# A cross-attention and MX feed-forward kernel: the hidden activations are scaled as they leave PSUM, and ScalarE copies the turned chunk last

**Trace summary.** The page is one execution under the profiler, slowest core; times in us unless marked ns, Lnnn a source line. Parts: engine busy times, 40 slices in busy tenths (PEclk is TensorE's granted clock), DMA queues, the critical chain, the costliest instruction groups (busy, mean ns, idle before and its releaser), DMA issues.

```text
span 735.4 us, 22882 instructions
## 1 busy us (share of the span) xinstructions
PE 697.9 (95%) x8792; PEld 470.3 (64%) x8837; DVE 641.2 (87%) x1427; ACT 531.8 (72%) x887; POOL 433.8 (59%) x451
## 2 busy tenths in 40 slices
PE   8999999999999999999999999999999999999996
PEld 4888888888888888887544444444444444444442
DVE  5588999999999999998889989889798888888886
ACT  4455576776777776775687887878878778778785
POOL 5677797887778787778444435444344433443442
PEclk9999999999999999999999999999999999999999
DMA  6333222322331231210000000000000000000001
GB/s 190 103 104 102 66 81 90 104 103 74 102 97 52 89 114 49 74 60 3 1 1 34 25 29 16 30 16 29 16 29 15 30 15 30 29 15 30 16 30 44
DMA packets 20988, 39.28 MB, mean 53 GB/s; under 512 B 2320, under 2 KB 2448, under 8 KB 20880
## 3 DMA queue, kind: packets, MB, share of 16 engines
q1 hardware_dynamic: 20880, 37.82, 15.4%
HBM read 29.43 MB, written 8.39 MB: 51 GB/s over the span
## 4 chain that ended last, share of the span: by engine, by line
PE 63%; DVE 15%; issue 10%; ACT 8%; POOL 3%; DVEq 0%; ACTq 0%; POOLq 0%
PE s_ps L567 17%; PE o_ps L528 14%; PE o_ps L593 6%; DVE pT L1053 5%; PE s_ps L439 5%; PE s_ps L513 4%; PE s_ps L493 4%; PE s_ps L479 4%; DVE ctx L1059 3%; PE turn L579 2%; ACT qT L722 2%; PE turn L447 2%; ACT pT L709 2%; PE turn L458 2%; DVE pT L1098 1%
## 5 line engine op out<-in xcount | busy, mean ns | idle before, releaser
L856 POOL TENSOR_TENSOR qT<-pT,ctx 128x512 fp8e4<-128x512 f32 x128 | 151.8, 1186 | 214.9 <-DVE ctx L1088 213.4
L722 ACT ACTIVATE qT<-qT 128x512 bf16<-128x512 fp8e4 x128 | 144.2, 1127 | 0.0
L567 PE MATMUL s_ps<-gateT,hT 128*128 128x512 bf16 x492 | 129.4, 381 | 9.4 <-DVE pT L1053 7.7
L528 PE MATMUL o_ps<-vals,pT 128*128 128x33 f32 x1024 | 124.9, 277 | 8.4 <-issue 8.4
L729 ACT ACTIVATE kT<-turn 128x512 bf16<-128x512 bf16 x128 | 76.4, 597 | 76.0 <-PE turn L579 75.6
L567 PE MATMUL s_ps<-upT,hT 128*128 128x512 bf16 x501 | 130.0, 380 | 0.6
L593 PE MATMUL o_ps<-downT,kT 128*128 128x512 bf16 x500 | 129.6, 379 | 0.8 <-DVE pT L1098 0.2
L528 PEld LDWEIGHTS o_ps<-vals,pT 128*128 128x128 f32 x1024 | 119.7, 192 | 15.6 <-issue 11.6
L1053 DVE TENSOR_TENSOR pT<-pT,s_ps 128x512 f32<-128x512 f32 x128 | 87.5, 684 | 44.8 <-ACT pT L709 40.9
L567 PEld LDWEIGHTS s_ps<-gateT,hT 128*128 128x128 bf16 x512 | 47.0, 98 | 71.1 <-DVE pT L1053 11.9
L1059 DVE TENSOR_REDUCE ctx<-pT 128x16 f32<-128x512 f32 x128 | 87.8, 686 | 4.4
(11 more groups left out here) (100 smaller groups left out, 1251.1 us busy)
## 6 DMA issues: line engine op xcount, KB each, us to landing
x<-x_dram SPq DMA_DIRECT2D x32, 256.0 KB, 2.7
ctx<-ctx_dram SPq DMA_DIRECT2D x32, 256.0 KB, 2.9
out_dram<-pT SPq DMA_DIRECT2D x32, 256.0 KB, 2.0
wraw<-w_gate_dram SPq DMA_DIRECT2D x16, 256.0 KB, 3.7
wraw<-w_up_dram SPq DMA_DIRECT2D x16, 256.0 KB, 4.0
wraw<-w_down_dram SPq DMA_DIRECT2D x16, 256.0 KB, 4.5
ident<-identity_dram SPq DMA_DIRECT2D x1, 64.0 KB, 1.9
```

Of the source, the lines that this page charges most:

```text
L528: mm = nc.tensor.matmul(outputs[:, head // HO, head % HO, :], pT[:, (n * 2 + half) % HALVES, r, g, :], vals[:, u, head, :], start=True, st ...
L567: mm = nc.tensor.matmul(to[:, s, :], hT[:, tile, k * P:(k + 1) * P], w[:, k, cols], start=(k == 0), stop=(k == NK - 1))
L722: nc.scalar.activation(blocks_last(fzb[:, s, :]), fz8[:, c % 3, :].rearrange("p (b j) -> p j b", b=NB), ACT.Copy).then_inc(fzb_ready, 1)
L856: nc.gpsimd.tensor_tensor(fz8[:, c % 3, :].rearrange("p (b j) -> p b j", b=NB), inter[:, s, :].rearrange("p (b j) -> p b j", b=NB), finv[: ...
```

**Starting point.**

- median of 3 runs: 738.79 us (738.79 to 739.48)
- the profiled execution's own time: 737.48 us
- its span, first to last instruction: 735.4 us
- busy: PE, DVE, ACT, POOL: 697.9 (95%), 641.2 (87%), 531.8 (72%), 433.8 us (59%)
- mean granted TensorE clock: 0.991

**Reference program.**

```python
    def _L0_ffn_ref(x, w_gate, w_up, w_down):
        def _mx_linear(x, w):
            return jnp.einsum('bsh,oh->bso', _q_act(x), _q_w(w))
        gate = _mx_linear(x, w_gate)
        up = _mx_linear(x, w_up)
        inter = jax.nn.silu(gate) * up
        return _mx_linear(inter, w_down)
    x = x + _L0_xattn_ref(_layernorm(x, axis=-1), ctx_2048, ctx_2048)
    x = x + _L0_ffn_ref(_layernorm(x, axis=-1), L0_ffn_w_gate, L0_ffn_w_up, L0_ffn_w_down)
    return x
```

**Modification.** The clamp reads `zb` from a buffer whose rows of 16 have a pitch of 18 elements, 33 rows instead of 32 (the last is zero), and writes a dense `zc` of 528 elements. The unscaled `zc` is transposed. The factors are spread to 128 columns by ScalarE (`facs`), transposed by TensorE as a fifth piece into the weights' PSUM half, and copied to `facT` by ScalarE. VectorE then multiplies the transposed activations by `facT` while it brings them from PSUM to `hT`; ScalarE's `copy_hidden` is gone. `TURN_H` is 16, so that tiles 22 to 31 are turned in the chunk stage. In the chunk stage ScalarE's `copy_chunk` is the last of its slot.

```diff
-TURN_H = 17
+TURN_H = 16
...
-        zb = sb("zb", [P, 2, D], BF16)
-        hq = sb("hq", [P, 3, D], BF16)
+        zb = sb("zb", [P, 2, BLOCK + 1, NB + 2], BF16)
+        zc = sb("zc", [P, 2, BLOCK + 1, NB], BF16)
+        facs = sb("facs", [P, P // NB, NB], BF16)
+        facT = sb("facT", [P, P], BF16)
...
+        turnf = turnw[:, 0:P]
...
             def turn_hidden(n):
-                pe.wait_ge(hq_ready, n + 1)
+                pe.wait_ge(zb_clamped, n + 1)
                 wait(pe, th_free, n)
                 wait(pe, tw_free, turns_until(n + TURN_H))
                 for k in range(NK):
-                    mm = nc.tensor.transpose(turnh[:, k * P:(k + 1) * P],
-                                             hq[:, n % 3, k * P:(k + 1) * P], identb[:, :])
-                mm.then_inc(th_ready, 1)
+                    nc.tensor.transpose(turnh[:, k * P:(k + 1) * P],
+                                        zc[:, n % 2, k * P // NB:(k + 1) * P // NB, :].rearrange("p j b -> p (j b)"),
+                                        identb[:, :])
+                pe.wait_ge(facs_ready, n + 1)
+                nc.tensor.transpose(turnf, facs[:, :, :].rearrange("p j b -> p (j b)"),
+                                    identb[:, :]).then_inc(th_ready, 1)
...
-            def copy_hidden(n):
+            def spread_factors(n):
+                act.wait_ge(fac_ready, n + 1)
+                wait(act, th_ready, n)
+                nc.scalar.activation(facs[:, :, :],
+                                     fac_of[:, n % 4, :].unsqueeze(1).to_broadcast([P, P // NB, NB]),
+                                     ACT.Copy).then_inc(facs_ready, 1)
+
+            def copy_factors(n):
                 act.wait_ge(th_ready, n + 1)
...
-                nc.scalar.activation(hT[:, n, :], turnh, ACT.Copy).then_inc(th_free, 1)
+                wait(act, th_free, n)
+                nc.scalar.activation(facT[:, :], turnf, ACT.Copy).then_inc(facT_ready, 1)
...
-                   (TURN_H, copy_hidden), (SCORE, exponentials), at(W_TURN1, copy_weights, 1)],
-                  [(1, silu), (5, copy_chunk), (3, widen_chunk), (2, factor)],
+                   (TURN_H, copy_factors), (SCORE, exponentials), (SCALE_H, spread_factors), at(W_TURN1, copy_weights, 1)],
+                  [(1, silu), (3, widen_chunk), (2, factor), (5, copy_chunk)],
...
-                  late=[(1, HIDDEN, hidden), (3, WIDEN_H, widen), (4, TURN_H, copy_hidden)])
+                  late=[(1, HIDDEN, hidden), (3, WIDEN_H, widen), (3, TURN_H, copy_factors), (5, SCALE_H, spread_factors)])
...
             def clamp_hidden(n):
...
-                nc.vector.tensor_scalar(zb[:, n % 2, :], zb[:, n % 2, :], ACT_MAX, -ACT_MAX, ALU.min, ALU.max
-                                        ).then_inc(zb_clamped, 1)
+                wait(dve, th_ready, n - 1)
+                nc.vector.tensor_scalar(zc[:, n % 2, :, :], zb[:, n % 2, :, 0:NB], ACT_MAX, -ACT_MAX,
+                                        ALU.min, ALU.max).then_inc(zb_clamped, 1)
 
             def scale_hidden(n):
-                dve.wait_ge(zb_clamped, n + 1)
-                wait(dve, th_ready, n - 2)
-                nc.vector.tensor_tensor(blocks_last(hq[:, n % 3, :]), blocks_last(zb[:, n % 2, :]),
-                                        fac_of[:, n % 4, :].unsqueeze(1).to_broadcast([P, BLOCK, NB]),
-                                        ALU.mult).then_inc(hq_ready, 1)
+                dve.wait_ge(facT_ready, n + 1)
...
+                nc.vector.tensor_tensor(hT[:, n, :].rearrange("p (k c) -> p k c", k=NK),
+                                        turnh.rearrange("p (k c) -> p k c", k=NK),
+                                        facT[:, :].unsqueeze(1).to_broadcast([P, NK, P]), ALU.mult
+                                        ).then_inc(th_free, 1)
...
-                        (6, SCALE_H, clamp_hidden), (7, SCALE_H, scale_hidden)])
+                        (6, SCALE_H, clamp_hidden), (5, TURN_H, scale_hidden)])
```

More of the change, by code:

```diff
@@ L317, in layers @@
         zb_clamped = sem("zb_clamped")
-        hq_ready = sem("hq_ready")
+        facs_ready = sem("facs_ready")
+        facT_ready = sem("facT_ready")
         th_ready = sem("th_ready")
@@ L676, in widen @@
                 act.wait_ge(z_ready, n + 1)
-                wait(act, hq_ready, n - 1)
-                nc.scalar.activation(blocks_last(zb[:, n % 2, :]),
+                wait(act, zb_clamped, n - 1)
+                nc.scalar.activation(zb[:, n % 2, 0:BLOCK, 0:NB],
                                      z8[:, n % 2, :].rearrange("p (b j) -> p j b", b=NB), ACT.Copy
                                      ).then_inc(zb_ready, 1)
-            def copy_hidden(n):
-                act.wait_ge(th_ready, n + 1)
[L684 to L688, removed]
-                nc.scalar.activation(hT[:, n, :], turnh, ACT.Copy).then_inc(th_free, 1)
+            def spread_factors(n):
[5 more added lines that the diff above has]
+            def copy_factors(n):
+                act.wait_ge(th_ready, n + 1)
+                wait(act, th_free, n)
+                nc.scalar.activation(facT[:, :], turnf, ACT.Copy).then_inc(facT_ready, 1)
             def copy_weights(n, kind):
@@ L876, in _ @@
             nc.vector.memset(amax[:, :, :], 0.0).then_inc(edge_ready, 1)
+            nc.vector.memset(zb[:, :, BLOCK, 0:NB], 0.0).then_inc(edge_ready, 1)
             dve.wait_ge(ident_in, 16)
@@ L964, in hidden_factors @@
                                         ).then_inc(inv_ready, 1)
-                wait(dve, hq_ready, n - 3)
+                wait(dve, facs_ready, n - 3)
                 nc.vector.tensor_scalar(fac[:, n % 4, :, :], powers_of.bitcast(F32), 16.0, None, ALU.mult
@@ L969, in clamp_hidden @@
             def clamp_hidden(n):
+                if n == 0:
+                    dve.wait_ge(edge_ready, 2)
                 dve.wait_ge(zb_ready, n + 1)
-                nc.vector.tensor_scalar(zb[:, n % 2, :], zb[:, n % 2, :], ACT_MAX, -ACT_MAX, ALU.min, ALU.max
-                                        ).then_inc(zb_clamped, 1)
+                wait(dve, th_ready, n - 1)
+                nc.vector.tensor_scalar(zc[:, n % 2, :, :], zb[:, n % 2, :, 0:NB], ACT_MAX, -ACT_MAX,
+                                        ALU.min, ALU.max).then_inc(zb_clamped, 1)
             def scale_hidden(n):
-                dve.wait_ge(zb_clamped, n + 1)
-                wait(dve, th_ready, n - 2)
-                nc.vector.tensor_tensor(blocks_last(hq[:, n % 3, :]), blocks_last(zb[:, n % 2, :]),
-                                        fac_of[:, n % 4, :].unsqueeze(1).to_broadcast([P, BLOCK, NB]),
-                                        ALU.mult).then_inc(hq_ready, 1)
+                dve.wait_ge(facT_ready, n + 1)
+                if n >= TILES - SPARE - 3:
+                    dve.wait_ge(st_done, TILES)
+                if n >= TILES - SPARE:
+                    dve.wait_ge(wM_steps, TILES // 2 * 2)
+                    dve.wait_ge(tw_ready, TILES // 2 * KINDS)
+                nc.vector.tensor_tensor(hT[:, n, :].rearrange("p (k c) -> p k c", k=NK),
+                                        turnh.rearrange("p (k c) -> p k c", k=NK),
+                                        facT[:, :].unsqueeze(1).to_broadcast([P, NK, P]), ALU.mult
+                                        ).then_inc(th_free, 1)
             def weight_maxima(n):
@@ L1102, in _ @@
                    (SCORE, limit_maxima), (W_MAXIMA, weight_maxima), (W_FACTORS, weight_factors),
-                   (W_POWERS, element_powers), (W_POWERS, weight_magic), (OUT, statistics2),
+                   (W_POWERS, element_powers), (W_POWERS, weight_magic), (TURN_H, scale_hidden),
+                   (OUT, statistics2),
                    (STATS, statistics), (OUT, mean_and_variance2), (STATS, mean_and_variance),
                    (HIDDEN, hidden_maxima), (SCALE_H, clamp_hidden), (HIDDEN, hidden_powers),
-                   (SCALE_H, scale_hidden), (HIDDEN, hidden_factors), (W_CLAMP, clamp_weights),
+                   (HIDDEN, hidden_factors), (W_CLAMP, clamp_weights),
                    (W_SCALE, scale_weights)],
```

**Effect.** New time over old: 0.9683, so faster.

The changed kernel takes 715.08 us, the median of four runs (714.38 to 716.92), against 738.79 us for four runs of the kernel before beside them (738.12 to 739.48). The ratio is 0.9683, with a 95% interval of 0.9663 to 0.9703: 23.7 us less, where the prediction had 18.6 less and a range that begins at 715. The profiled execution took 715.2 us, with a span of 713.4 us.

What follows compares the result with a forecast made beforehand. It took VectorE, waiting for GpSimd, to hold PE in the attention stage, and PE, with waits around late tiles, to pace the chunk stage. 5.5 + 11.3 + 1.8 = 18.6 us off 738.79 gave 720.2 us, range 715 to 730.

Steps and rivals of the forecast that it cites:

- Rival 1: Attention stage: VectorE's scaling runs at f32 pace, 0.69 us, because it reads PSUM; 722.2 us in all; chance 0.20.
- Rival 4: Attention stage: the clamp still waits for GpSimd, so 0.7 us of the step shown stays; 722 us; chance 0.06.
- rival 5: Chunk stage: every chunk's own clamp comes beside GpSimd's rounding and slows the slots; some 754 us; chance 0.05.
- The term was 5.5 us: Attention stage: of PE's 8.4 us wait before `weigh`, 5.5 us go, bounds 2.5 and 8.4.
- rival 2: Attention stage: VectorE, pinned to `facT`, still holds PE; gain there 0, 725.7 us; chance 0.12.
- The prediction's own sign, steps of 10.1: Attention stage: steps come down to about 10.1 us; the prediction is wrong if they stay at 10.7.
- the wait that the change adds: Attention stage: VectorE's scaling now waits for `facT`, losing 0.54 us in the step shown, some 0.2 in the other kind.
- theory D: Attention stage, from the experiments: some 3.4 of the 7 us gained belong to fewer half-clock stretches; no chance given.
- The term was 11.3: Chunks 8 to 126: of 12.7 us of waits, 11.3 go, bounds 6 and 12.3.
- the second wait: Chunk stage: each late tile's wait of 0.37 to 0.38 us at `products` after VectorE's late clamp and scaling; was to go.
- Rival 3: Chunk stage: ScalarE's order brings no slack; 6 us gained there, 0.5 in the tail; 726.8 us; chance 0.10.
- The term was 1.8: End of the program: earlier last silu (1.1 us) and earlier last widening (0.7) save 1.8 us, bounds 0.5 and 2.8.

Runs made afterwards that it cites:

- the fifth experiment: Changed kernel with weights loaded one step earlier, VectorE's scaling moved behind the layer norms: 712.56 us, against 710.79 without that move on the same chip.
- e2_scaling_only: Changed kernel with ScalarE's old order, its copy of the turned chunk second in its slot: 724.45 us, ratio 0.9831.
- e7_widen_twice: Changed kernel with ScalarE widening each of the late tiles 24 to 31 twice: 719.89 us, ratio 0.9750.
- e4_again: Changed kernel with the weights' loads issued one step earlier (W_LOAD 3 instead of 4), repeated on another chip: 710.79 us, ratio 0.9626.
- e8_before_widen_twice: Kernel before the change with ScalarE widening each of the late tiles 24 to 31 twice: 747.64 us, ratio 1.0121.
- e1_order_only: Kernel before the change with only ScalarE's copy of the turned chunk moved last in its slot: 725.14 us, ratio 0.9843.
- e5_scale_later: Changed kernel with weights loaded one step earlier and VectorE's scaling moved behind the two layer norms and their sums: 712.56 us, ratio 0.9644.

**Why the prediction was right, and where it wasn't.**

**Clamp and scaling.** The prediction took 0.43 and 0.42; they are 0.419 and 0.424 in the median. Rival 1 falls: the scaling reads one operand from PSUM and takes 424 ns, while the f32 multiplication out of PSUM takes 687. The Trainium skill's rule in "VectorE: DVE Perf Modes", section "The perf-mode tier table (the rule you actually need)", that any PSUM operand leaves a tensor_tensor only the single pace, doesn't agree with this row, and the measurement decides. The section "Why PSUM operands drop a tier" of the same page leaves 16-bit operands in PSUM the double pace and f32 the single one; with that both rows agree. Rival 4 falls with the clamp's maximum of 422 ns, and rival 5 with L1085, whose median is still 283 ns.

**The attention stage.** The term was 5.5 us and the stage gave 7.2. The direction and the place were right, and rival 2 falls: PE's listed wait before `weigh` was to go from 8.4 to about 3 us and went to 4.2. But the size was off for three reasons that pull in opposite ways.

The first is that the term was added up from the list of waits, which counts less than the steps lose. In the twelve steps of the earlier trace rows the list has 5.8 us, while they take 0.63 us each more than the four late ones, 7.6 in all. The prediction's own sign, steps of 10.1, is worth 7.2 us in these twelve alone, more than the whole term. Where nothing disturbs them, the steps of the kernel after do reach it. From the first of these divisions to the second are four steps, 10.16 us each:

```profile
195.83 0.69 DVE L929 TENSOR_TENSOR attn<-o_ps,rsum 128x512 f32<-128x512 f32 x1
236.45 0.69 DVE L929 TENSOR_TENSOR attn<-o_ps,rsum 128x512 f32<-128x512 f32 x1
```

The second is the failed step, "the wait that the change adds": it counted the wait for `facT` and not the one for the load of the weights, to which VectorE now comes earlier. In the twelve steps that wait rose from 0.8 to 4.8 us. The longest:

```profile
178.03 1.75 DVE L1005 TENSOR_REDUCE wamax<-wraw 128x48 f32<-128x1536 f32 x1 [1.43 <-DMA wraw<-w_down_dram]
```

The four steps in which VectorE waits over 1 us for the load take 10.6 to 10.9 us. With the load earlier they are gone, and the twelve steps take 10.16 in the mean. The wait for `facT`, which the prediction did count, costs nothing: without it the steps are the same, as the fifth experiment shows.

The third is a stretch at 1.2 GHz, described below, in a step of 11.59 us. In two traces with the same attention stage and the load as late, but no such stretch in these twelve steps, `e2_scaling_only` and `e7_widen_twice`, they take 10.25 and 10.28 us; in the kernel after, with it, 10.45.

Clamp and scaling together took in the twelve steps before

```profile
149.72:278.15 128.43, 8.82 (x12) 0.99 0.29 95
149.72:278.15 128.43, 14.50 (x12) 0.99 0.29 95
```

and take after

```profile
143.32:268.77 125.45, 5.02 (x12) 0.99 0.27 89
143.32:268.77 125.45, 5.06 (x12) 0.99 0.27 89
```

(first the clamp, then the scaling: 23.32 less 10.08, 13.2 us saved). The steps could become no more than 7.6 us shorter, to the pace of the late ones, and became 3.0 shorter. VectorE's idle time rose from 4.2 to 10.4 us (length of the window less busy time, in the earlier trace rows and above). Its weight instructions also meet GpSimd elsewhere: the rounding of the hidden activations used to fall beside L1015 (now L1034) and falls beside L1025 (now L1044), so that the one goes from 11.20 to 6.67 us and the other from 3.38 to 7.72; the weights' clamp and scaling (L1033 and L1043 before) grow from 3.27 to 4.50 and from 5.66 to 6.87. Together the four lines take 2.2 us more. Rival 2 had named such collisions, but they don't hold the steps: in `e4_again` the four lines take as long (6.62, 7.72, 4.95 and 6.89 us), and the steps take 10.16.

**The granted clock.** Stretches of 3.41 us in which PE had 1.2 GHz instead of 2.4 stand at 115, 191, 286 and 351 us in the trace before, and at 187 and 344 after. One of each:

```profile
286.12:289.53 3.41, 3.41 (x64) 3.02 (x65) 3.16 (x8) 2.24 (x3) 3.41 (x4) 0.50 0.00 0
```

```profile
186.96:190.37 3.41, 3.41 (x73) 3.02 (x75) 2.84 (x4) 1.65 (x2) 2.92 (x3) 0.50 0.00 0
```

Both begin some 2 us after PE had waited before `weigh`: 0.82 us until 284.13, and 0.56 us until 185.03. Of the seven waits of over 0.8 us in the trace before, five have no such stretch behind them, so what lets the clock fall stays open. The attention stage has two stretches fewer after, but that doesn't explain its gain. Before, the steps that hold one are no longer than the others, 10.72 to 10.75 us where all lie between 10.6 and 10.8; there VectorE set the pace. The one with the stretch at 191 us:

```profile
187.13 0.69 DVE L918 TENSOR_TENSOR attn<-o_ps,rsum 128x512 f32<-128x512 f32 x1
197.87 0.69 DVE L918 TENSOR_TENSOR attn<-o_ps,rsum 128x512 f32<-128x512 f32 x1
```

In the kernel after, the step that holds one takes 11.59 us, some 1.4 more than undisturbed ones, and `e7_widen_twice`, which has none in this stage, comes to its first gate product at 335.08 us instead of 337.13. So in these traces the clock took 1.4 to 2 us away from the stage's gain, and theory D fails for that stage. In the medians a part can be clock: three runs of the kernel before with a mean clock of 0.995, as in most runs of the kernel after, took 735.73 to 736.19 us, eight with 0.991 took 736.86 to 739.25, some 2 us more. Where that time lies no trace shows, since the one of the kernel before has 0.991.

**The chunk stage.** The term was 11.3 and chunks 8 to 126 gave 12.7; they were to take about 336 and took 334.4. The mechanism of the order is borne out: 1.67 us of slack read against 1.66, silu 1.18 us late behind a late widening against 1.3, and the doubled widening shows where the slack ends. The size was off in the 1 us that was to stay: nothing stays, so that the gain lies above the upper bound of 12.3. What was wrong beside it is the cause given for the second wait, VectorE's shorter clamp and scaling: it is enough (5.4 us with the old order), but the slack alone removes nearly all of that wait too (10.5 us with the old clamp and scaling). The first eight chunks gave another 1.4 us (29.05 to 27.61 from the first gate product to the multiplication of chunk 8), counted at nothing. Each of the two has a stretch at 1.2 GHz in it; without one, the old order takes 28.33 (`e8_before_widen_twice`) and the new one 26.90 (`e1_order_only`), also 1.4 apart. Rival 3 falls.

**The end.** The term was 1.8 and the end gave 1.45. Silu starts 1.12 us earlier against the last gate product (3.11 to 1.99 after it), the last widening 1.98 (8.58 to 6.60). But from that widening to the last residual it is now 4.70 us instead of 4.14: the copy of the chunk before, which stood ahead of the widening, now waits behind it (706.56 above). The new order takes back there 0.56 of what it gives.

Together: 7.2, 1.4, 12.7 and, from the multiplication of chunk 126 to the end, 0.7 make the 22.0 us of the spans. The medians differ by 1.7 more, as the runs of the kernel before lie above its profiled execution and those of the kernel after don't.

That 715.08 lies inside the range of 715 to 730 is luck. The bounds of the terms added up to 23.5 us and 715.3, and were rounded to 715; the measured gain of 23.7 is beyond them. Against the 18.6 of the sum, the attention stage gave 1.7 more, chunks 8 to 126 1.4 more, the first eight chunks 1.4 and the medians 1.7 that no term had; from chunk 126 on it was 1.1 less.

**What to carry to other kernels.**

When an engine that is nearly full gets shorter work, ask what it will come to earlier, and whether that is ready: here a load that had been early enough became a wait, and issuing it one step earlier was worth another 3 to 4 us. Size a gain by the length of steps or slots, not by the list of waits alone: three times here the steps lost more than the list had (7.6 against 5.8 us, 6.8 against 5.2, and 12.7 against 8.9 in the chunk stage before). Slack bought on one engine by order alone can be worth as much as shorter work on another, and the two don't add up where they remove the same wait; run each alone. A slack that is read from a timeline is best confirmed by adding a known length of work to it.

**What the runs showed of the hardware.**

- A bf16 multiplication of 128 x 512 with one operand in PSUM takes 411 to 427 ns in all 32 instances. The one from SBUF alone (L1100) has the same median, 425, but takes up to 1122; f32 out of PSUM takes 687.
- A bf16 clamp of 33 rows of 16 at a pitch of 18 takes 417 to 422 ns whatever GpSimd does; the same with 32 rows takes 282 to 1231.
- With the wait for `facT` gone (`e5_scale_later` against `e4_again`), VectorE was busy for 5.3 us more in the same 224 us, its weight clamp beside GpSimd for 1.29 us instead of 0.74, and fifteen steps took the same time within 0.03 us.
- A stretch of 3.41 us at 1.2 GHz left steps at 10.72 to 10.75 us where VectorE set the pace, and made a step of 11.59 us where the undisturbed ones take 10.1 to 10.2.
